# Small SBUF tables moved behind the large buffers of a graph layer with residual norm

### Which function is being tuned?

```python
def conv(x, a, eps, W, b):              # x is [4096, 128], a is [4096, 4096]
    ax = a @ x
    h = ax + (1.0 + eps[0]) * ax
    for i in range(3):
        h = relu(h @ W[i].T + b[i])
    return h

def reference(x, adj, x2, eps1, eps2, W1, b1, W2, b2, Wm, bm):
    out1 = conv(x,  adj, eps1, W1, b1)
    out2 = conv(x2, adj, eps2, W2, b2)
    merged = concatenate((out1, out2), axis=1) @ Wm.T + bm
    return layernorm(x + merged)        # over the last axis, eps 1e-5
```

### Which lines change?

The declarations of SBUF tensors are put in another order, and nothing else is changed. All large buffers come first, `bm_rows` (512 bytes per partition) is the last of them, and the tables of 4 to 96 bytes come behind. `h`, `h_hi`, `h_lo`, `resid`, `y` and `normed` then lie at multiples of 512 bytes from the adjacency buffers. What stands ahead of `bias` keeps its address.

```diff
         w_split = sb("w_split", [P, NW, 2, D], F32R)
-        bias = sb("bias", [P, BRANCHES, LAYERS])
-        eps_raw = sb("eps_raw", [P, BRANCHES])
-        scale = sb("scale", [P, BRANCHES])
-        ln_eps = sb("ln_eps", [P, 1])
-        bm_rows = sb("bm_rows", [P, 1, D])
-        w_merge = sb("w_merge", [P, BRANCHES, D])
-        merge_stats = sb("merge_stats", [P, BRANCHES, 6])
-        merge_mean = sb("merge_mean", [P, BRANCHES, 2])
-        resid_stats = sb("resid_stats", [P, Q // 2, 6])
-        resid_mean = sb("resid_mean", [P, Q // 2, 2])
-        square = sb("square", [P, Q // 2, D])
         h = sb("h", [P, BRANCHES, C])
         h_hi = sb("h_hi", [P, BRANCHES, C], F32R)
         h_lo = sb("h_lo", [P, BRANCHES, C], F32R)
         resid = sb("resid", [P, Q, D])
         y = sb("y", [P, Q, D])
         normed = sb("normed", [P, Q, D])
+        w_merge = sb("w_merge", [P, BRANCHES, D])
+        square = sb("square", [P, Q // 2, D])
+        warm = sb("warm", [P, C], BF16)
+        bm_rows = sb("bm_rows", [P, 1, D])
+
+        bias = sb("bias", [P, BRANCHES, LAYERS])
+        eps_raw = sb("eps_raw", [P, BRANCHES])
+        scale = sb("scale", [P, BRANCHES])
+        ln_eps = sb("ln_eps", [P, 1])
+        merge_stats = sb("merge_stats", [P, BRANCHES, 6])
+        merge_mean = sb("merge_mean", [P, BRANCHES, 2])
+        resid_stats = sb("resid_stats", [P, Q // 2, 6])
+        resid_mean = sb("resid_mean", [P, Q // 2, 2])
         stats = sb("stats", [P, Q, 6])
         mean_var = sb("mean_var", [P, Q, 2])
         std = sb("std", [P, Q])
         rstd = sb("rstd", [P, Q])
-
-        warm = sb("warm", [P, C], BF16)
```

### Where does the old version spend its time?

How to read it: one execution, slowest core, us unless ns; L and a number is a source line. 1 busy time by engine, 2 the same in 40 slices (tenths; PEclk the granted TensorE clock), 3 DMA queues, 4 the chain that set the end, 5 groups by cost and what they waited for, 6 DMA issues and landing times.

```text
span 408.7 us, 5463 instructions
## 1 busy us (share of the span) xinstructions
PE 403.5 (99%) x1925; PEld 336.9 (82%) x1925; DVE 228.0 (56%) x322; ACT 198.2 (48%) x264; POOL 19.6 (5%) x27
## 2 busy tenths in 40 slices
PE   8999999999999999999999999999999999999996
PEld 5788888888888888888888888888888888898895
DVE  5887583842648245581556805658066570756433
ACT  5866366423573145730476306762065720846044
POOL 0002000010000100010000200002000020000100
PEclk9999999999999999999999999999999999999999
DMA  7999866760747507494174833568245781530100
GB/s 279 406 396 405 347 208 190 247 229 0 257 155 269 193 12 263 139 315 144 58 250 156 280 128 101 207 193 282 90 140 172 227 295 40 191 119 2 51 2 26
DMA packets 23387, 76.26 MB, mean 187 GB/s; under 512 B 2960, under 2 KB 3728, under 8 KB 23376
## 3 DMA queue, kind: packets, MB, share of 16 engines
q1 hardware_dynamic: 21888, 71.97, 50.6%
q0 software_dynamic: 1200, 3.93, 2.8%
q10 hardware_dynamic: 288, 0.20, 0.2%
HBM read 73.99 MB, written 2.10 MB: 186 GB/s over the span
## 4 chain that ended last, share of the span: by engine, by line
PE 98%; DVE 1%; ACT 0%; issue 0%; ACTq 0%
PE agg L576 26%; PE agg L578 26%; PE agg L577 25%; PE merged L657 3%; PE agg L611 3%; PE agg L621 3%; PE agg L616 3%; PE layer L645 3%; PE layer L648 3%; PE layer L646 3%; PE agg L698 1%; PE agg L593 0%; PE layer L676 0%; PE agg L597 0%; PE agg L602 0%; PE merged L665 0%
## 5 line engine op out<-in xcount | busy, mean ns | idle before, releaser
L576 PE MATMUL agg<-adj_hi,x_hi 128*128 128x512 f32 (+1 forms) x488 | 184.3, 378 | 0.0
L578 PE MATMUL agg<-adj_hi,x_lo 128*128 128x512 f32 (+1 forms) x488 | 183.5, 376 | 0.0
L577 PE MATMUL agg<-adj_lo,x_hi 128*128 128x512 f32 (+1 forms) x488 | 183.1, 375 | 0.0
L417 DVE TENSOR_TENSOR adj_lo<-adj_raw,adj_hi 128x1024 fp32r<-128x1024 f32 (+1 forms) x128 | 151.0, 1224 | 36.6 <-ACT adj_hi L271 34.9
L271 ACT ACTIVATE adj_hi<-adj_raw 128x1024 fp32r<-128x1024 f32 (+1 forms) x128 | 127.0, 1050 | 21.0 <-PE agg L578 12.8
L577 PEld LDWEIGHTS agg<-adj_lo,x_hi 128*128 128x128 f32 x488 | 91.9, 188 | 17.1
L578 PEld LDWEIGHTS agg<-adj_hi,x_lo 128*128 128x128 f32 x488 | 91.8, 188 | 17.1
L576 PEld LDWEIGHTS agg<-adj_hi,x_hi 128*128 128x128 f32 x488 | 91.9, 188 | 16.7
L424 DVE TENSOR_TENSOR h_lo<-agg,h_hi 128x512 fp32r<-128x512 f32 (+1 forms) x16 | 10.8, 675 | 85.1 <-ACT h_hi L298 85.1
L298 ACT ACTIVATE h_hi<-agg 128x512 fp32r<-128x512 f32 (+1 forms) x16 | 9.3, 584 | 96.0 <-PE agg L578 96.0
L431 DVE TENSOR_TENSOR h_lo<-h,h_hi 128x512 fp32r<-128x512 f32 (+1 forms) x31 | 21.2, 683 | 37.7 <-ACT h L305 37.7
(11 more groups left out here) (83 smaller groups left out, 187.8 us busy)
## 6 DMA issues: line engine op xcount, KB each, us to landing
adj_raw<-adj_tiles SPq DMA_DIRECT2D x126, 512.0 KB, 4.5
x_raw<-x_units SPq DMA_DIRECT2D x15, 256.0 KB, 6.1
resid<-x POOLq DMA_DIRECT2D x8, 256.0 KB, 3.8
out<-normed POOLq DMA_DIRECT2D x7, 256.0 KB, 2.5
adj_raw<-adj_tiles SPq DMA_DIRECT2D x4, 256.0 KB, 3.8
w_raw<-w_in_out SPq DMA_DIRECT2D x1, 512.0 KB, 7.1
x_raw<-x_units ACTq DMA_DIRECT2D x1, 128.0 KB, 3.4
x_raw<-x_units SPq DMA_DIRECT2D x1, 128.0 KB, 3.1
```

The costliest lines, as they stand in the source:

```text
L417: nc.vector.tensor_tensor(adj_lo[:, u % RING, start:], adj_raw[:, u % RING, start:], adj_hi[:, u % RING, start:].bitcast(F32), ALU.subtrac ...
L576: nc.tensor.matmul(agg[s][:, at], xh, ah, start=kt == 0, stop=False)
L577: nc.tensor.matmul(agg[s][:, at], xh, al, start=False, stop=False)
L578: mm = nc.tensor.matmul(agg[s][:, at], xl, ah, start=False, stop=kt == KT - 1)
```

### How fast was the old version?

| | |
|---|---|
| time, median of 3 runs | 411.06 us (410.43 to 411.77) |
| the profiled execution, time / span | 410.26 us / 408.7 us |
| PE (TensorE matmul) busy | 403.5 us, 99% |
| DVE (VectorE) busy | 228.0 us, 56% |
| ACT (ScalarE) busy | 198.2 us, 48% |
| POOL (GpSimd) busy | 19.6 us, 5% |
| granted TensorE clock, mean | 0.999 of full speed |

### What was expected?

TensorE was taken as the bound, 98% of the chain. Of at most 1.6 us (0.7 layers, 0.9 behind) none was expected to go; 0.2 us of gain was counted, 411.06 to 410.9 us, range 409.5 to 412.0 us.

### Faster or slower?

Change in run time: -0.42%.

The changed kernel takes 409.46 us, median of 8 runs (408.73 to 410.27), against 411.63 us for the kernel before (8 runs, 410.28 to 412.71). The ratio is 0.9958, 95% interval 0.9944 to 0.9971, so it is faster by 0.4%, about 1.7 us (1.2 to 2.3 us by the interval).

The account below looks back on a forecast made before the run.

Parts of the forecast that it names:

- gain of 0.2 us in the forecast: Whole kernel: 411.06 to 410.9 us, no difference that can be told from zero; chance 0.71 for within 0.3%.
- That TensorE bounds the kernel and only access speeds can change: TensorE work is 98% of the chain; no instruction, wait, byte count or order changes, only access speed to moved rows.
- Where the time could come from: TensorE: at most 0.7 us in 135 layer matmuls and 0.9 us in the stretch behind them, 1.6 us in all.
- the slow stretch behind them: Eleven matmuls behind a stage's six layer matmuls, 231 ns each against 227 ns later; 0.9 us over 21 stages.
- What the excess is due to: Extra 5 ns per layer matmul and 4 ns behind: a cost of running beside ScalarE and VectorE, which stays.
- The way to the other side: Accesses to h clash with TensorE's reads, tied to address: about 409.4 us, 0.4% faster; chance of over 0.3% faster 0.18.
- The opposite danger: Rows aligned with the adjacency collide oftener, doubling the excess: about 412.6 us; chance of over 0.3% slower 0.11.
- VectorE's 6 ns in an h_lo: VectorE: off-grid h_lo 692 ns, on-grid x_lo 686; 47 operations make 0.3 us, nearly all hidden behind matmuls.

### Why was the prediction right on where time could go, and wrong on whether it would?

The time came out at 409.46 us, faster by 0.42%; forecast was 410.9 us with 0.71 on no difference, and only 0.18 on faster. The time lies at the very lower end of the range of 409.5 to 412.0 us, 0.04 us past it. The gain of 0.2 us in the forecast was an allowance and no sum of priced terms.

- **That TensorE bounds the kernel and only access speeds can change: right.** The instructions and their order stayed the same, TensorE waits longer only at the start, where loads landed later in this execution, and it carries 96% of the chain after the change.
- **Where the time could come from: right, and its size nearly.** The forecast counted 0.7 us in the layer matmuls and 0.9 us in the slow stretch behind them, 1.6 us together, as the most that could go. They measured 0.6 and 1.0 us. From the first layer matmul to the last merge matmul the kernel went from 350.05 to 348.30 us, 1.75 us; most of what goes beyond 1.6 us, 0.12 us, is in the matmuls behind the merges, which had not been counted.
- **What the excess is due to: wrong, and this decided the forecast.** It said that the stretch behind the layers reads the adjacency, which doesn't move, so that the excess had to be a cost of running beside ScalarE and VectorE, which stays. Both halves fail. With h, the residual, y and the output rows 320 bytes off and only h_hi and h_lo on the grid, ScalarE and VectorE worked on off-grid rows beside the matmuls, and the starts in the layers and behind them lay 227 ns apart; from the first layer matmul to the last merge matmul the kernel took 348.41 us. With h_hi and h_lo alone off, it was 349.94 us, and the adjacency matmuls behind the third layer of a chunk, where no other engine touches h_hi or h_lo, were as slow as the others (2.54 us for eleven). A matmul can be slow because of what TensorE read before it.
- **The way to the other side: the right time by the wrong mechanism.** The prediction gave 409.4 us for a clash of accesses to h with TensorE's reads, tied to the address. The 1.6 us did go with the alignment, but the accesses that matter are TensorE's own.
- **The opposite danger, rows on the grid colliding more often (412.6 us; 411.06 and 1.6 add up to 412.7): not seen.** No stretch behind the layers became slower; the starts there now lie 227 ns apart.
- **VectorE's 6 ns in an h_lo: read as a cost of the off-grid place, and it is none.** h_lo took 692 ns before and 691 after the change. It was off the path, and the time doesn't hang on it.

The main cause of the gain: TensorE streams the adjacency, then h_hi and h_lo, then the adjacency again. When h_hi and h_lo lie off the 512-byte grid of the adjacency and the weights, each such visit costs 80 ns, 30 ns over the six layer matmuls and 50 ns over the eleven adjacency matmuls that follow. There are 21 visits, three in each of seven chunks; 18 of them cost 80 ns and the last three, behind matmuls of half the width, 53 ns, 1.6 us together. Moving h_hi and h_lo by 320 bytes and nothing else cost 1.64 of the 1.75 us again; moving all large buffers by 64 bytes together cost nothing, so it is the distance between them that counts. With the weights of the layers moved off by the same 320 bytes as h, h_hi and h_lo, 48 of the 80 ns remained. The adjacency and x were never at different offsets, so it isn't shown which of these two h_hi and h_lo have to lie on a grid with, and why such a visit costs time stays open.

The Trainium skill, "SBUF — State Buffer", section "Who interferes with whom", says that among the engines only the port pair shared by VectorE and GpSimd causes contention, and that PE and ACT never wait on anyone. The run with h, the residual, y and the output rows off the grid agrees: in the layers and behind them matmul starts stayed at 227 ns beside ScalarE and VectorE. Taken with the trace of before, that rule would have pointed away from the other engines, and to TensorE's own streams.

### What carries over to other kernels?

Where TensorE is the bound, read the distance between matmul starts, and count a stretch of 231 ns beside one of 227 ns as lost time that a neighbour's operands may cause. Lay all buffers that TensorE streams at distances that are multiples of 512 bytes, with small tables behind them; here a shift of 64 bytes lost the whole gain and one of 128 bytes most of it, while moving all of them together by 64 bytes cost nothing. A distance of 256 bytes was not tried. The whole effect is 0.4% of this kernel.

### What did the runs show of the hardware that was not expected?

- **TensorE takes several matmuls to return to its pace.** After a visit to off-grid operands it needed eleven adjacency matmuls at 231 ns on average, the single distances from 224 to 236 ns, before it was back at 227. A break of another kind, a pause at the start of the kernel, leaves the same trace. Timeline of PE in the changed kernel, first chunk, groups of four matmuls on tensors that are all on the grid:

```profile
12.75 1.16 PE L611 MATMUL agg<-adj_hi,x_hi 128*128 128x512 f32 x4
13.76 1.08 PE L616 MATMUL agg<-adj_hi,x_lo 128*128 128x512 f32 x4
14.68 1.08 PE L621 MATMUL agg<-adj_lo,x_hi 128*128 128x512 f32 x4
15.59 1.07 PE L611 MATMUL agg<-adj_hi,x_hi 128*128 128x512 f32 x4
16.50 1.07 PE L616 MATMUL agg<-adj_hi,x_lo 128*128 128x512 f32 x4
```

  The four from 12.75 us are broken by a pause (1.01 us), the next four take 0.92 us (230 ns each), those from 14.68 us 229 ns each, and those from 15.59 us on 0.91 us (227 ns each). The single distances agree too: behind this pause they read 233, 236, 224, 231, 236, 228, 233, 230 and then 227 ns, and in the kernel before, behind the layer matmuls at 111.16 us, 234, 236, 224, 231, 235, 229, 232, 231 and then 227 ns. The sequence also stands in the changed kernel behind the seventh merge, again with all operands on the grid. That the off-grid operand acts as such a break of the rhythm fits these traces, but was only inferred; what in TensorE's reads keeps the rhythm stays open.
- **The cost depends on the offset in a graded way**: 1.75 us from the first layer matmul to the last merge matmul with the wide rows 64 or 320 bytes off, 1.25 us at 128 bytes, none at 0 (and none with all large buffers moved by 64 together). With the layer weights off by the same 320 bytes as h, a stage took 1.38 and 2.52 us instead of 1.39 and 2.54.
- **The rhythm repeats to 10 ns** in 18 of the 21 stages (the last three follow matmuls of half the width), and the two layouts with the wide rows 320 bytes off both gave 350.05 us between the same two matmuls, so that one profile shows a difference of 0.11 us that is smaller than the intervals of the timed ratios.
- The Trainium skill, "TensorE: Matmul & The Clock Gate", section "Back-to-back issue gap", gives about 131 ns for each matmul of 512 columns in a sustained stream and about 216 ns for an isolated one. In these runs no layout came below 227 ns on average over a steady stretch of the adjacency matmuls of 512 columns, with the granted clock at 0.999 of full speed in the profiles of both kernels. For these fp32r matmuls the measurement decides.
